# Clearing the attention's operand tiles on GpSimd in the pair stages of unit 1 instead of after its first root

### Which function is being tuned?

```python
for i in range(LAYERS):                       # 2 layers, DIM 128, 8 heads
    Y = _msr(_layernorm(X, ln1_w[i], ln1_b[i]), ...) + X      # retention
    h = _layernorm(Y, ln2_w[i], ln2_b[i])
    h = jax.nn.gelu(h @ ffn_w1[i] + ffn_b1[i], approximate=False)
    X = h @ ffn_w2[i] + ffn_b2[i] + Y
...
x = _layernorm(x + X)
xn = _layernorm(x) * ln_g + ln_b
q, k, v = xn @ wq, xn @ wk, xn @ wv           # split into 32 heads of 4
o = softmax(q k^T / 2) v @ wo + x
y = gelu(o @ w1[e] + b1[e]) @ w2[e] + b2[e]
return _layernorm(x + y)
```

### What does the change do?

The call that fills the tiles of unit 0 or 1 stands in GpSimd's program at the step `PAIR_0` of unit 1 in layer 0 or 1, ten steps later than before, and behind two waits: until ScalarE and VectorE have written `q_own` of unit 1 in that layer. The fills themselves are the same.

```diff
                 if what == "retention":
                     retention(*at)
-                    if tuple(at) == (1, 0, ROOT_1):
-                        set_ones(0)
-                    if tuple(at) == (1, 1, ROOT_1):
-                        set_ones(1)
+                    for l in range(LAYERS):
+                        if tuple(at) == (1, l, PAIR_0):
+                            pool.wait_ge(even_done, pass_no(1, l))
+                            pool.wait_ge(odd_done, pass_no(1, l))
+                            set_ones(l)
```

### Where does the old version spend its time?

One profiled execution on the slowest core, in us unless ns is written; L12 is line 12 of the kernel. 1 busy time (PEld: TensorE's weight loads), 2 busy tenths in 40 slices (PEclk: granted clock), 3 DMA queues, 4 the chain that ended last, 5 costly groups with the idle time before them and its releaser, 6 DMA issues.

```text
span 310.0 us, 5265 instructions; the slowest of 8 cores (303.2 to 310.0 us)
## 1 busy us (share of the span) xinstructions
PE 240.4 (78%) x2072; PEld 144.4 (47%) x2072; DVE 193.3 (62%) x399; ACT 132.6 (43%) x246; POOL 72.6 (23%) x123
## 2 busy tenths in 40 slices
PE   0748999488782999938794789888878887888891
PEld 0325678356541568725672323344434443433591
DVE  1496774654359487475334698688788879740125
ACT  1112204333212120614164336578587768666740
POOL 4590000312187000034235221112122112110003
PEclk9996999869977799978799855599999999999997
DMA  7920000000000000000007730000000000000001
GB/s 150 290 104 0 2 1 2 0 0 2 0 0 1 0 2 2 1 0 2 0 0 158 164 85 2 3 0 2 2 2 1 2 2 2 0 2 2 0 2 69
DMA packets 4776, 8.22 MB, mean 27 GB/s; under 512 B 528, under 2 KB 3856, under 8 KB 4624
## 3 DMA queue, kind: packets, MB, share of 16 engines
q1 hardware_dynamic: 4032, 7.23, 8.5%
q10 hardware_dynamic: 720, 0.66, 1.0%
HBM read 4.21 MB, written 0.52 MB: 15 GB/s over the span
## 4 chain that ended last, share of the span: by engine, by line
PE 57%; DVE 22%; issue 8%; ACT 6%; POOL 2%; DMA 2%; ACTq 1%; POOLq 0%; DVEq 0%; SPq 0%
PE bank L634 10%; PE bank L616 8%; DVE mx L1095 6%; PE bank L479 6%; PE bank L444 5%; PE bank L432 5%; DVE xh L182 4%; PE bank L543 4%; ACT prob_a L838 3%; PE bank L676 2%; PE bank L536 2%; PE bank L461 2%; PE bank L466 2%; DMA pack<-first 2%; PE bank L574 2%
## 5 line engine op out<-in xcount | busy, mean ns | idle before, releaser
L1095 DVE TENSOR_REDUCE mx<-bank 128x2 f32<-128x512 f32 x128 | 80.0, 684 | 16.4 <-PE bank L598 15.1
L838 ACT ACTIVATE prob_a<-bank 128x512 f32<-128x512 f32 x128 | 69.5, 605 | 28.7 <-PE bank L616 28.6
L616 PE MATMUL bank<-q_less,k_rows 32*128 32x256 bf16 x256 | 35.1, 288 | 12.2 <-DVE mx L1095 9.0
L598 PE MATMUL bank<-k_rows,q_rows 32*128 32x256 bf16 x256 | 41.9, 295 | 2.5 <-DVE mx L1095 2.5
L634 PE MATMUL bank<-prob_a,v_ones 128*32 128x256 f32 x512 | 36.9, 408 | 0.7 <-ACT prob_a L838 0.7
L461 PE MATMUL bank<-pack,xh 128*128 128x128 f32 x40 | 9.2, 373 | 30.1 <-DVE xh L182 30.1
L1048 DVE TENSOR_TENSOR scratch<-bank,pack 128x512 f32<-128x512 f32 x32 | 20.2, 684 | 13.0 <-PE bank L432 12.8
L616 PEld LDWEIGHTS bank<-q_less,k_rows 32*128 32x128 bf16 x256 | 10.6, 93 | 37.1 <-ACT prob_a L838 25.1
L174 POOL TENSOR_TENSOR var<-mv,eps 128x4 f32<-128x4 f32 x10 | 2.0, 199 | 105.4 <-DVE mv L167 105.4
L479 PE MATMUL bank<-hT,pack 128*128 128x512 f32 x32 | 22.8, 866 | 2.7 <-ACT hT L758 2.7
L950 POOL CAST m_part<-mx 128x16 bf16<-128x16 f32 x16 | 4.0, 253 | 78.9 <-DVE mx L1095 78.9
(11 more groups left out here) (115 smaller groups left out, 374.0 us busy)
## 6 DMA issues: line engine op xcount, KB each, us to landing
q_rows<-part_a SPq DMA_DIRECT2D x12, 128.0 KB, 2.4
pack<-third SPq DMA_DIRECT2D x1, 1286.0 KB, 14.1
pack<-second SPq DMA_DIRECT2D x1, 901.0 KB, 10.4
k_rows<-part_a SPq DMA_DIRECT2D x7, 128.0 KB, 2.5
pack<-fourth SPq DMA_DIRECT2D x1, 835.0 KB, 15.6
k_rows<-part_a ACTq DMA_DIRECT2D x5, 128.0 KB, 4.2
pack<-first SPq DMA_DIRECT2D x1, 580.0 KB, 6.4
x<-x SPq DMA_DIRECT2D x2, 256.0 KB, 5.6
```

Source lines behind the costliest of these rows:

```text
L598: m = nc.tensor.matmul(A_BANK[(a * QUADS + j) % 3][:, i * L:(i + 1) * L], q_rows[u][rows_of(j), t, q0:q0 + P], k_rows[u][rows_of(j), t, s ...
L616: m = nc.tensor.matmul(B_BANK[place["exp", T, f] % RING][:, i * L:(i + 1) * L], k_rows[u][rows_of(j), t, k0:k0 + P], q_less[T // MT % 2][r ...
L838: nc.scalar.activation(prob_a[T % 2][:, b_head(f)].rearrange("p k q -> p (k q)"), B_BANK[place["exp", T, f] % RING][:], ACT.Exp, scale=AE ...
L1095: nc.vector.tensor_reduce(mx[a // TILES][:, :, a % TILES, j], A_BANK[(a * QUADS + j) % 3][:].rearrange("p (q k) -> p q k", q=2), AX.X, ALU.max
```

### What were the times without the change?

| | |
|---|---|
| median of 3 runs | 310.69 us (308.17 to 311.97) |
| the profiled execution | 311.79 us, its span 310.0 us on core 0 |
| spans of the 8 cores | 303.2 to 310.0 us, granted clocks 0.893 to 0.915 |
| busy share of PE, DVE, ACT, POOL | 78%, 62%, 43%, 23% |
| the chain that ended last | PE 57%, DVE 22%, issue 8%, ACT 6%, POOL 2% |
| fills in layer 0, layer 1 | 12.22 to 23.45 us, 87.50 to 98.73 us |
| `q_own` of unit 1 written | 37.1 us (DVE L1031), 37.1 us (ACT L775) in layer 0 |
| granted clock, 17 to 23 us, 23 to 37 us, 37 to 52 us | 0.96, 0.77, 1.00 |
| granted clock, 92 to 98 us, 98 to 112 us, 112 to 127 us | 0.97, 0.77, 1.00 |

### Did it help?

The kernel now needs 4.8% less time.

The changed kernel takes 295.97 us, against 311.33 us for the kernel before (medians of 4 runs each); the ratio is 0.952, with a 95% interval of 0.9435 to 0.9605. The profiled execution took 296.12 us, and its slowest core has a span of 294.3 us (core 7; before 310.0 us, core 0). That measure is 304.7 to 307.5 us for the kernel before (306.1 on average) and 290.0 to 292.3 us for the changed one (291.3).

What follows compares the result with a forecast made beforehand. VectorE's normalisation of unit 1, held up by GpSimd's fills, was taken to bound the kernel where the change acts. Gains of 10.2 + 4.4 = 14.6 us, counted as 13.7, gave 310.7 - 13.7 = 297.0 us, range 292.5 to 301.5.

Steps and rivals of the forecast that it cites:

- the form of the instruction: Unit 1's normalisation: fills hold up only instructions reading and writing on-chip memory with one tensor operand; 6.85 and 7.56 us, not 1.11.
- the fills move behind the writing of `q_own`: GpSimd's fills, 11.2 us, run in the pair stage, ending before the group statistics' copy; nobody waits until the split stage.
- The stall's part of the sum: Unit 1's transposes start earlier: 18.77 instead of 23.66 us in layer 0 (4.9 us), 93.6 instead of 98.93 in layer 1 (5.3 us).
- The clock's part: TensorE behind its lost idle gap: if the clock stays up, 1.8 us in key projection and 0.4 us in transposes per layer.
- The 0.77: Granted clock quoted for TensorE behind its idle gap, where the key projection took 3.78 us, the later query projection 1.94 us.
- the 14.6 us of the sum: Whole gain over both layers: 10.2 us from earlier transposes plus 4.4 us from the clock, of which 13.7 us were counted.
- The 0.9 us taken off: Allowance for VectorE and ScalarE having to follow: only 13.7 us of the 14.6 us gain were counted.
- The strongest way to a slower kernel: Pair stage: fills hold up the masking as they did the normalisation, 11.2 us per layer, giving 319 us; chance of slower 0.02.

### Why was the prediction right?

The prediction said 297.0 us (292.5 to 301.5) and faster; 295.97 us were measured.

**The main cause.** While GpSimd fills the attention's tiles, VectorE's normalisation of unit 1 is held up: its four chunks take 6.85 us in layer 0 and 7.56 us in layer 1 instead of 1.11. Unit 1's transposes wait for it, and with them the score pairs of both units. The prediction put this down to the form of the instruction, one tensor operand read from and written to on-chip memory, and not to the fills in general. That is shown by the kernel in which the fills stayed where they were and only this normalisation was written with a second tensor operand: it takes 1.13 us in the middle of the fills, and the kernel takes 0.9531 times the time of before (0.9448 to 0.9614), against the change's 0.952. The next operations of the old form, the writing of `q_own` above all, then took 2.51 and 2.82 us instead of 0.48. The prediction's words were still too wide: a sum over one tensor in on-chip memory (`TENSOR_REDUCE`, `v_mean<-pack`) took 0.42 us with a fill beside it in the kernel before and 0.42 us without one in the changed kernel. What the runs show held is `TENSOR_SCALAR`. The lines of the kernel before, then of the changed one:

```profile
12.57 0.42 DVE L1160 TENSOR_REDUCE v_mean<-pack 128x16 f32<-128x256 f32 x1 [1.67 <-DMA pack<-second]
```

```profile
12.76 0.42 DVE L1161 TENSOR_REDUCE v_mean<-pack 128x16 f32<-128x256 f32 x1 [2.75 <-DMA pack<-second]
```

That the form decides is what the Trainium skill states (page "SBUF — State Buffer", section "Who interferes with whom"): a `tensor_scalar` that goes through both of VectorE's port pairs contends with GpSimd, and an instruction with two tensor inputs contends only with a GpSimd instruction that reads. The trace agrees on both: 6.85 us for the first, and 0.69 us for the rotation of two tensors beside a fill, which only writes.

**The waits, not the place, carry it.** The prediction took it that the fills move behind the writing of `q_own`. With the call moved and the two waits left out, the fills started at 10.7 us as soon as the root was done, the normalisation took 6.09 us, and the kernel 310.48 us, the same as before.

**The stall's part of the sum.** It was put at 4.9 us in layer 0 and 5.3 us in layer 1. Measured on the slowest core of each kernel, from the start of unit 0's key rotation on VectorE to the start of unit 1's transposes on TensorE, it is 4.4 us in layer 0 (8.85 us before, 4.45 after) and 5.5 us in layer 1 (9.54, 4.06). It is not the 5.7 and 6.5 us by which the normalisation itself got shorter: TensorE has the value and gate projections to finish first.

**The clock's part.** It was put at 2.2 us in each layer, if the clock stays up: 1.8 us for the key projection, read from a slow and a fast projection, and 0.4 us for the transposes, for which the prediction showed no row. The clock does stay up: the granted clock is 1.00 from 17 to 30 us, where it was 0.50 between 23 and 27 us (of the levels of 2.4 and 1.2 GHz). The key projection takes 1.98 us instead of 3.78 and the transposes 0.60 instead of 1.12; 2.25 and 2.2 us remain once the stall's part is taken out. (The 0.77 that the prediction quotes is a mean over 14 us, from 23 to 37 us.) That it is idle time of TensorE that costs it, and not the stall of VectorE as such, is shown by the kernel before with five and seven extra matmuls in the gap: the stall of 6.75 us stayed, the clock stood at 1.00, the projection took 1.98 us on all eight cores in both layers, and the median span of a die's four cores fell from about 306 us to 301.6 to 303.7. The Trainium skill says (page "TensorE: Matmul & The Clock Gate", section "Part 1: The HAM clock gate") that the clock is set by how busy the array has been; the runs agree.

**The sum and what was taken off it.** From unit 0's to unit 1's key rotation, the slowest core gains 6.65 us in layer 0 (14.65 us before, 8.00 after) and 7.7 us in layer 1 (15.29, 7.60): 14.3 us, close to the 14.6 us of the sum. Over all eight cores the mean gains are 6.6 and 7.6 us, together 14.2: the stall gives 4.6 and 5.8 us of it, the clock 2.0 and 1.9. The 0.9 us taken off because VectorE and ScalarE have to follow came from no row, and hardly any of it shows: ScalarE's evaluation `hT` starts 0.10 us behind the end of the transposes instead of 0.03, because the gate's tanh is still running. With only layer 1's fills moved, the median span of a die was 298.5 us, halfway between 306 and 291: the two layers add up.

**The masking isn't held up.** The strongest way to a slower kernel was that the fills hold up the pair stage, for 319 us. The 32 maskings are as long as before, the longest too, with the fills beside them in the changed kernel. They read their scores from the accumulators and one more tensor. Before, then after (durations min/median/max in ns):

```profile
L1048 DVE TENSOR_TENSOR scratch<-bank,pack x32: 678/681/692, 33.2 to 126.1; 128x512 f32<-128x512 f32 x32
```

```profile
L1049 DVE TENSOR_TENSOR scratch<-bank,pack x32: 679/681/693, 26.3 to 112.8; 128x512 f32<-128x512 f32 x32
```

**Where luck came in.** The kernel's time is that of its slowest core, and another core is the slowest one in each kernel. The mean span of the eight cores fell from 306.35 to 291.81 us, by 14.5 us, of which the two stretches above are 14.2; the slowest core's fell by 15.7. The difference is not the change's work. Behind the rotations of layer 1 the slowest core was 2.4 us faster (205.3 us to the end, now 202.95), but the mean of the eight cores was 202.4 us before and after: the slowest core of the kernel before stood out there, with a granted clock of 0.50 still from 188 to 196 us, where core 3 had 1.00. Between the layers, from unit 1's key rotation in layer 0 to unit 0's in layer 1, the slowest core lost 1.1 us (59.93, now 61.07), with unit 0's projections at 6.29 us instead of 5.40 and a granted clock of 0.57 from 80 to 86 us; the mean of the eight cores was 61.00 us before and 60.70 after. The prediction has no term for such spread between the cores, 6.8 us in one execution of the kernel before. That its 297.0 us came within about 1 us of the measured time is in part luck: the 0.9 us taken off made the gain too small, and a clock term 0.2 to 0.3 us too large in each layer made up for some of it.

### What carries over to other kernels?

Where a `TENSOR_SCALAR` of VectorE, from and to on-chip memory, takes several times its usual duration, look at what GpSimd does beside it: long fills that nobody needs soon belong in a stretch in which VectorE runs other forms, here maskings and rotations with two tensor operands, and a wait, not the place in the program, puts them there. If they can't be moved, give the one operation on the path a second tensor operand: here this cost 0.02 us for four chunks and gave nearly the same 5%, but the next `TENSOR_SCALAR` then took the hold. Count the wait of TensorE for such a stall twice, once as idle time and once as the clock behind it: about 2 us on top of 4.4 to 5.8 us here. And compare the same stretch on all cores before a difference between the slowest two is explained.

### What did the runs show of the hardware?

- Fills issued back to back hold VectorE as one block. In the kernel before the first chunk waited past the end of the fill of `k_rows` (19.18 us) until the end of the fill of `v_ones` (22.84 us). The Trainium skill (page "SBUF — State Buffer", section "Who interferes with whom") has the shared pair held for the whole instruction. If the hold ended with each fill, the chunk, waiting since 16.75 us, would have got in at 19.18 us; it did not. By the profile the next fill starts at 19.12 us, 0.06 us ahead of that end.
- With a wait that left 0.06 us between the fills, two of the four chunks got in at each gap: where the normalisation met one gap the next fill held the other two (a chunk of 3.82 us), and where it met two gaps all four were through in 4.33 us, instead of 7.99 us on the same core before.
- Size does not free an operation from the hold. In the kernel whose normalisation has the second tensor operand, a `TENSOR_SCALAR` of 2 columns took 2.38 us beside a fill and 0.16 us without one.
- The last, short fill of the ones (pieces of 4 elements, 0.55 us) did not hold it: the three chunks behind the first ran beside it, 0.22 us apart, and were done 0.76 us behind the long fill.
- The end of the stall hangs on the end of the fills, not on the chunk's start. In the kernel with four extra matmuls unit 0's projections of layer 1 took 3.70 us instead of 5.40, the normalisation started 2.9 us behind the first fill instead of 3.8, and it waited 8.46 us instead of 7.56: the end stayed 0.76 us behind the long fill.
